# A different opening for a two-layer graph network: warm-up products, three chunks in quarters, a fifth buffer, and row statistics on another engine

**Profile.** How to read it: one execution, slowest core, us unless ns; L and a number is a source line. 1 busy time by engine, 2 the same in 40 slices (tenths; PEclk the granted TensorE clock), 3 DMA queues, 4 the chain that set the end, 5 groups by cost and what they waited for, 6 DMA issues and landing times.

```text
span 758.2 us, 9391 instructions
## 1 busy us (share of the span) xinstructions
PE 746.3 (98%) x3478; PEld 626.0 (83%) x3478; DVE 558.3 (74%) x592; ACT 324.9 (43%) x293; POOL 0.2 (0%) x4
## 2 busy tenths in 40 slices
PE   6999999999999999999999999999999999999997
PEld 5888888888888888888888888888888888888886
DVE  6999999898998989999799554735646455454545
ACT  5643634424353343533576344353442434434352
POOL 0000000000000000000000000000000000000000
PEclk9999999999999999999999999999999999999999
DMA  8944545545454464545556546465454645555420
GB/s 302 392 179 174 216 158 205 193 167 198 170 186 167 169 218 167 174 159 195 193 194 245 216 153 220 167 214 202 166 194 173 242 166 181 179 217 198 166 91 29
DMA packets 34228, 143.95 MB, mean 190 GB/s; under 512 B 8352, under 2 KB 16672, under 8 KB 18080
## 3 DMA queue, kind: packets, MB, share of 16 engines
q1 hardware_dynamic: 34064, 143.54, 52.6%
q10 hardware_dynamic: 144, 0.13, 0.1%
HBM read 139.40 MB, written 4.26 MB: 189 GB/s over the span
## 4 chain that ended last, share of the span: by engine, by line
PE 98%; DMA 1%; DVE 0%; ACT 0%; SPq 0%; issue 0%
PE gathered L652 92%; PE lin L681 6%; PE gathered L750 1%; DMA raw<-adj_t 1%; DVE stats L604 0%; DVE summed L598 0%; ACT adj_hi L319 0%; ACT done L373 0%; ACT root L368 0%; DVE done L644 0%; ACT feat_hi L318 0%; SPq L228 0%; ACT deg_part L382 0%; DVE rstd L612 0%; DVE mean_var L608 0%
## 5 line engine op out<-in xcount | busy, mean ns | idle before, releaser
L399 DVE TENSOR_TENSOR adj_lo<-raw,adj_hi 128x2048 fp32r<-128x2048 f32 x126 | 288.5, 2290 | 145.7 <-ACT adj_hi L271 144.3
L271 ACT CAST adj_hi<-raw 128x2048 fp32r<-128x2048 f32 x126 | 241.6, 1917 | 315.9 <-PE gathered L652 290.3
L652 PE MATMUL gathered<-adj_hi,feat_hi 128*128 128x512 f32 x1016 | 253.7, 391 | 6.6 <-ACT adj_hi L319 6.6
L652 PE MATMUL gathered<-adj_hi,feat_lo 128*128 128x512 f32 x1016 | 252.8, 390 | 0.0
L652 PE MATMUL gathered<-adj_lo,feat_hi 128*128 128x512 f32 x1016 | 252.8, 390 | 0.0
L652 PEld LDWEIGHTS gathered<-adj_hi,feat_hi 128*128 128x128 f32 x1016 | 190.5, 189 | 45.5 <-ACT adj_hi L319 6.6
L652 PEld LDWEIGHTS gathered<-adj_hi,feat_lo 128*128 128x128 f32 x1016 | 191.4, 188 | 39.9
L652 PEld LDWEIGHTS gathered<-adj_lo,feat_hi 128*128 128x128 f32 x1016 | 191.3, 188 | 39.8
L412 DVE TENSOR_TENSOR deg_acc<-deg_acc,raw 128x2048 f32<-128x2048 f32 x48 | 109.7, 2285 | 0.0
L278 ACT CAST gath_hi<-gathered 128x1024 fp32r (+1 forms) x15 | 15.3, 1017 | 82.4 <-PE gathered L652 82.4
L447 DVE TENSOR_TENSOR gath_lo<-gathered,gath_hi 128x1024 fp32r<-128x1024 f32 x15 | 18.1, 1209 | 34.5 <-ACT gath_hi L278 34.5
(11 more groups left out here) (58 smaller groups left out, 179.6 us busy)
## 6 DMA issues: line engine op xcount, KB each, us to landing
raw<-adj_t SPq DMA_DIRECT2D x126, 1024.0 KB, 4.8
out<-done SPq DMA_DIRECT2D x7, 512.0 KB, 3.6
rows<-x SPq DMA_DIRECT2D x6, 512.0 KB, 9.6
raw<-adj_t SPq DMA_DIRECT2D x8, 256.0 KB, 5.1
rows<-x SPq DMA_DIRECT2D x8, 128.0 KB, 4.3
done<-w_t SPq DMA_DIRECT2D x1, 512.0 KB, 12.2
deg_four<-deg_turned SPq DMA_DIRECT2D x32, 2.0 KB, 1.8
out<-done SPq DMA_DIRECT2D x3, 128.0 KB, 1.7
```

Of the source, the lines that this page charges most:

```text
L271: nc.scalar.copy(adj_hi[:, k % SPLIT, :], raw[:, k % RAW, :]).then_inc(hi_ready, 1)
L399: nc.vector.tensor_tensor(adj_lo[:, k % SPLIT, :], raw[:, k % RAW, :], adj_hi[:, k % SPLIT, :].bitcast(F32), ALU.subtract).then_inc(lo_rea ...
L652: return nc.tensor.matmul(half(gathered, parity, h, WIDE), half(feat, k * JB + j, h, P), half(adjacency, k % SPLIT, j, WIDE), start=start, ...
```

**Old kernel.**

| | before |
|---|---|
| time, median of 3 runs | 760.21 us (759.57 to 760.59) |
| the profiled execution: its time, its span | 759.96 us, 758.2 us |
| TensorE busy | 746.3 us (98%) |
| VectorE busy | 558.3 us (74%) |
| ScalarE busy | 324.9 us (43%) |
| chain of work that ended last | 98% TensorE, 1% DMA |
| TensorE's idle time with a releaser, all | 6.6 us, once, at the begin |
| 128x2048 subtraction, VectorE | 126 times, 2.290 us each |
| 128x2048 copy, ScalarE | 126 times, 1.917 us each |
| statistics, VectorE | 60 times, 0.418 us each |

**Reference program.**

```python
def L0(x, adj, W, b):                     # W is 256 x 256
    return adj @ (x @ W.T + b)            # adj is 4096 x 4096, float32

def L1(x, adj, W, b):
    dis = (adj.sum(axis=1) + 1e-8) ** -0.5
    return ((dis[:, None] * adj * dis[None, :]) @ x) @ W.T + b

x = layernorm(x + L0(x, adj, W0, b0))     # eps 1e-5, over the 256 features
x = layernorm(x + L1(x, adj, W1, b1))
```

**Patch.** The changed opening has these parts.

- TensorE multiplies a tile of ones nine times (512 columns each) before its first product of data; the results are read by nobody.
- Three chunks instead of two come in pieces. x is laid out by partition on the host; its first block is loaded by ScalarE's queue and copied to its high part by VectorE.
- A fifth buffer, `raw_more`, holds chunk 4 of row 0; chunks 5, 6, 7 take the buffers of chunks 0, 1, 2.
- VectorE's order in rows 0 and 1 is written out by hand: the degree additions of row 0 come in the order 1, 2, 5, 3, 6, and those of chunks 7 and 4 in row 1.
- In all rows but the last, sum and spread of each block are taken by ScalarE's accumulating Copy and Square (into an unused PSUM tile) and no longer by VectorE's `bn_stats` and `bn_aggr`.

```diff
-EARLY = 2
+EARLY = 3
+WARM = 9
+        raw_more = sb("raw_more", [P, JB * WIDE])
+        def raw_of(g, k):
+            if same(g, 0) and k >= RAW:
+                return raw_more[:, :] if k == RAW else raw[:, k - RAW - 1, :]
+            return raw[:, k % RAW, :]
...
 # loads
-                for q in range(EARLY * JB):
+                def load_piece(q):
                     k, j = divmod(q, JB)
-                    sp.dma_start(rows[:, q, :], x_v[k, :, j, :]).then_inc(piece_loaded[q], 16)
                     sp.dma_start(half(raw, k, j, WIDE), adj_t[0, k, :, j, :]).then_inc(piece_loaded[q], 16)
-                for k in range(EARLY, CH):
-                    sp.dma_start(rows[:, k * JB:(k + 1) * JB, :], x_v[k]).then_inc(x_loaded[k - EARLY], 16)
-                    if k >= RAW:
-                        sp.wait_ge(deg_added, max(k - RAW, 1))
-                    load_chunk(0, 0, k)
-                    if k == 5:
-                        sp.dma_start(w_raw, ...
+                load_piece(0)
+                sp.dma_start(rows[:, 1, :], x[:, 1, :]).then_inc(x_first_loaded[1], 16)
+                load_piece(1)
+                sp.dma_start(rows[:, 2:JB, :], x[:, 2:JB, :]).then_inc(x_loaded[0], 16)
+                load_piece(2)
+                load_piece(3)
+                for k in range(1, EARLY):
+                    load_x(k)
+                    for q in range(k * JB, (k + 1) * JB):
+                        load_piece(q)
+                for k in range(EARLY, RAW + 1):
+                    load_x(k)
+                    load_chunk(0, 0, k)
+                load_x(5)
+                load_x(6)
+                sp.dma_start(w_raw, ...
+                sp.wait_ge(deg_added, 1)
+                load_chunk(0, 0, 5)
+                load_x(7)
+                load_chunk(0, 0, 6)
+                sp.wait_ge(deg_added, 2)
+                load_chunk(0, 0, 7)
+                for k in range(CH):
+                    if k < RAW - 1:
+                        sp.wait_ge(deg_added, {0: 3, 1: 5, 2: 6}[k])
+                    elif k == RAW - 1:
+                        sp.wait_ge(deg_added, 4)
+                    else:
+                        sp.wait_ge(deg_added, CH - 1 + max(k - RAW, 1))
+                    load_chunk(1, 1, k)
...
 # ScalarE
+                def spreads(g, pair):
+                    blocks = range(2 * pair, 2 * pair + 2)
+                    both = slice(2 * pair, 2 * pair + 2)
+                    for b in blocks:
+                        act.wait_ge(row_summed, IB * g + b + 1)
+                        nc.scalar.activation(scrap[:, b, :], summed[:, b, :], ACT.Copy,
+                                             accum_out=total[:, b:b + 1]).then_inc(row_totalled, 1)
+                    act.wait_ge(row_totalled, IB * g + 2 * pair + 2)
+                    nc.scalar.activation(centre[:, both], total[:, both], ACT.Copy,
+                                         scale=-1.0 / F).then_inc(row_centred, 1)
+                    act.wait_ge(row_centred, IB // 2 * g + pair + 1)
+                    for b in blocks:
+                        nc.scalar.activation(scrap[:, b, :], summed[:, b, :], ACT.Square, bias=centre[:, b:b + 1],
+                                             accum_out=spread[:, b:b + 1]).then_inc(row_spread, 1)
+                act.dma_start(rows[:, 0, :], x[:, 0, :]).then_inc(x_first_loaded[0], 16)
...
 # VectorE
-                    for b in blocks:
-                        dve.wait_ge(row_summed, IB * g + b + 1)
-                        nc.vector.bn_stats(stats[:, b, :], summed[:, b, :]).then_inc(row_stats, 1)
...
+                def first_row():
+                    g = 1
+                    split_chunk(g, 0)
+                    split_gathered(0)
+                    add_degrees(0, 7)
+                    split_chunk(g, 1)
+                    add_degrees(0, 4)
+                    fold_degrees(0)
+                    split_chunk(g, 2)
+                    add_degrees(g, 1)
+                    turn_degrees(0)
+                    split_chunk(g, 3)
...
+                nc.vector.memset(gath_lo[:, 0:WIDE].bitcast(F32), 1.0).then_inc(warm_ready, 1)
+                dve.wait_ge(x_first_loaded[0], 16)
+                nc.vector.tensor_copy(feat_hi[:, 0, :], rows[:, 0, :]).then_inc(first_feat_ready, 1)
...
-                add_degrees(0, 1)
-                split_x(EARLY)
-                for k in range(EARLY, CH):
-                    split_chunk(0, k)
-                    if k > EARLY:
-                        add_degrees(0, k - 1)
-                    if k < CH - 1:
-                        split_x(k + 1)
+                split_x(3)
+                split_chunk(0, 3)
+                add_degrees(0, 1)
+                split_x(4)
+                split_chunk(0, 4)
+                add_degrees(0, 2)
+                split_x(5)
+                split_chunk(0, 5)
+                add_degrees(0, 5)
+                split_x(6)
+                split_chunk(0, 6)
+                add_degrees(0, 3)
+                split_x(7)
+                split_chunk(0, 7)
+                add_degrees(0, 6)
                 split_w(0)
                 dve.wait_ge(bias_loaded, 16)
-                row(1, 0)
+                first_row()
...
 # TensorE
+                pe.wait_ge(warm_ready, 1)
+                for _ in range(WARM):
+                    nc.tensor.matmul(lin[:, 0:2, :], gath_lo[:, 0:P], gath_lo[:, 0:WIDE], start=True, stop=True)
+                pe.wait_ge(first_feat_ready, 1)
```

More of the change, by code:

```diff
@@ L45 @@
 QUADS = P // SQUARE
-assert EARLY == SPLIT and CH % RAW == 0 and CH % SPLIT == 0 and IB == JB
+assert SPLIT <= EARLY < RAW and CH % RAW == 0 and CH % SPLIT == 0 and IB == JB
 def same(g, n):
@@ L54, in graph_layers @@
 def graph_layers(nc, x, adj_t, w_t, biases, deg_turned, out):
-    x_v = x.rearrange("(k j p) f -> k p j f", p=P, j=JB)
     out_v = out.rearrange("(r b p) f -> r p b f", p=P, b=IB)
@@ L92, in graph_layers @@
         mean_var = sb("mean_var", [P, IB, 2])
+        total = sb("total", [P, IB])
+        centre = sb("centre", [P, IB])
+        spread = sb("spread", [P, IB])
         root = sb("root", [P, 2, IB])
@@ L99, in graph_layers @@
         lin = psum("lin", [P, IB, F])
+        scrap = psum("scrap", [P, IB, F])
         raw_loaded = [sem(f"raw_loaded{s}") for s in range(RAW)]
-        x_loaded = [sem(f"x_loaded{k}") for k in range(EARLY, CH)]
+        more_loaded = sem("more_loaded")
+        x_loaded = [sem(f"x_loaded{k}") for k in range(CH)]
+        x_first_loaded = [sem(f"x_first_loaded{j}") for j in range(2)]
         piece_loaded = [sem(f"piece_loaded{q}") for q in range(EARLY * JB)]
@@ L114, in graph_layers @@
         feat_lo_ready = sem("feat_lo_ready")
+        warm_ready = sem("warm_ready")
+        first_feat_ready = sem("first_feat_ready")
         piece_hi_ready = sem("piece_hi_ready")
@@ L136, in graph_layers @@
         row_summed = sem("row_summed")
-        row_stats = sem("row_stats")
-        row_moments = sem("row_moments")
+        row_totalled = sem("row_totalled")
+        row_centred = sem("row_centred")
+        row_spread = sem("row_spread")
         root_ready = sem("root_ready")
@@ L185, in load_chunk @@
                 def load_chunk(g, row, k):
-                    sp.dma_start(raw[:, k % RAW, :].rearrange("p (j i) -> p j i", j=JB),
-                                 adj_t[row, k]).then_inc(raw_loaded[k % RAW], 16)
+                    if same(g, 0) and k == RAW:
+                        signal = more_loaded
+                    elif same(g, 0) and k > RAW:
+                        signal = raw_loaded[k - RAW - 1]
+                    else:
+                        signal = raw_loaded[k % RAW]
+                    sp.dma_start(raw_of(g, k).rearrange("p (j i) -> p j i", j=JB),
+                                 adj_t[row, k]).then_inc(signal, 16)
                 def return_degrees(g):
@@ L223, in store_row @@
                     sp.dma_start(out_v[g - ROWS], done[:, :, :]).then_inc(out_stored, 16)
-                for q in range(EARLY * JB):
+                def load_piece(q):
                     k, j = divmod(q, JB)
-                    sp.dma_start(rows[:, q, :], x_v[k, :, j, :]).then_inc(piece_loaded[q], 16)
                     sp.dma_start(half(raw, k, j, WIDE), adj_t[0, k, :, j, :]).then_inc(piece_loaded[q], 16)
-                for k in range(EARLY, CH):
-                    sp.dma_start(rows[:, k * JB:(k + 1) * JB, :], x_v[k]).then_inc(x_loaded[k - EARLY], 16)
-                    if k >= RAW:
-                        sp.wait_ge(deg_added, max(k - RAW, 1))
-                    load_chunk(0, 0, k)
-                    if k == 5:
-                        sp.dma_start(w_raw, w_t.rearrange("l p h o -> p l (h o)")).then_inc(w_loaded, 16)
-                        sp.dma_start(bias[:, :, :], biases.partition_broadcast(P)).then_inc(bias_loaded, 16)
@@ L238, in _, with load_x @@
-                with sp.Fori(1, ROWS) as g:
+                def load_x(k):
```

(119 more changed lines are left out.)

**Estimate beforehand.** The prediction took TensorE to set the end, with only the begin to shorten: 760.2 - 2.9 (begin) + 0.9 (largest wait) = 758.2 us, 8 times in 10 between 756.6 and 760.2.

**Effect.** New time over old: 1.0044, so close to no change.

The changed kernel is slower: 762.97 us (762.71 to 764.73, 6 runs) against 760.17 us (759.57 to 760.59, 6 runs), a ratio of 1.0044 (95% interval 1.0034 to 1.0053), or 2.8 us. The profiled execution took 762.71 us, with a span of 760.9 us.

A forecast was written before the change was run, and what follows sets the result against it.

The forecast's parts named there:

- What bounds the kernel: Whole kernel: TensorE sets the end, with no wait of note after its first product, so only the begin can be shortened.
- The gain at the begin, 2.9 us: Begin of the kernel: 2.0 us from the products of ones plus 0.9 us from the earlier first load and shorter chain.
- The earlier load and the shorter chain: Begin: first adjacency piece issued 0.46 us earlier, the 0.4 us copy of x out of the chain; gain 0.9 us.
- the products of ones: Begin: nine products at 1.3 to 5.2 us carry most of TensorE's half-rate stretch of about 2.6 us; gain 2.0 us.
- The waits in row 0, 0.9 us: Chunks 3 and 5: late low parts, buffers or loads take back 0.9 us, allowed for the largest wait.
- the slow pairs at the begin: Begin: six pairs of products at half rate after TensorE stood idle, 6 x 0.43, about 2.6 us.
- The strongest way to the other side: Rows 0 and 1: waits on late loads and VectorE add up to 5 us, giving 762.3 us; slower by over 0.2%: 0.13.
- VectorE's full queue: Rows 0 and 1: VectorE, busy 10.00 of 10 and 19.93 of 20 us, delivers low parts and freed buffers late.

**Why the prediction was wrong.**

Predicted were 758.2 us, 2.0 us less than before; measured were 762.97 us, 2.8 us more.

**What bounds the kernel: right.** The forecast took TensorE as what sets the end, and TensorE has no wait of note after its first product in the kernel before. After about 105 us the traces of before and after keep a constant distance (2.85 us there, 2.84 us at the end), so all of the difference arises in rows 0 and 1, and the statistics moved from VectorE to ScalarE changed nothing later. In the stretch of 100 to 700 us VectorE is busy 19.1 us less (438.73 to 419.64) and ScalarE 52.7 us more (255.46 to 308.16), both beside a TensorE that is never idle there.

**The gain at the begin, 2.9 us: right as a sum.** The earlier load and the shorter chain were put at 0.9 us, and the first product starts 0.81 us earlier (5.80 us, not 6.61); at the last quarter of chunk 0 TensorE is 3.01 us ahead in all. The split was off: the products of ones were put at 2.0 us, but in a kernel without them (and with one transfer moved in row 1) TensorE comes to that quarter only 1.56 us later than in the changed one (12.14 against 10.58 us), so 1.45 us of the lead stand without them.

**The waits in row 0, 0.9 us: right in size, in part by luck.** The forecast priced the largest of the waits on late loads and on VectorE. The lead shrinks from 3.01 to 2.13 us before chunk 4 of row 1, by 0.88 us, but this is the sum of two waits, 0.56 us at chunk 3 and 0.32 us at chunk 5, where the forecast looked for them. In the traces of the other kernels with the nine products of ones the same loss is 0.7 to 2.0 us.

**The step that failed** is that the forecast took "0.9 us for the largest of these waits" as all that goes back, and named late loads only in row 0, at chunks 3 and 5; the return of the degrees it did not look at. The wait that decided is at chunk 4 of row 1, and it is 3.24 us. **The main cause:** in both kernels the load of that chunk stands, in the one queue of transfers, behind the return of row 0's degrees, a store and four loads that begin only when VectorE has turned (transposed and summed) the degrees. VectorE's new order turns them at 68 us instead of 59.7 us. So the chunk's buffer is free at 68.06 us, but its load is issued at 71.92 us. With the turn alone (0.7 us of work) moved ahead of the subtraction of chunk 2, right behind the fold of the degrees, the kernel took 759.12 us, 3.85 us less, and faster than the kernel before (0.9986, interval 0.9976 to 0.9995), though the buffer then came free 1.4 us later.

**The second half of the loss was not thought of.** After the wait of 3.24 us TensorE ran 16 products in 5.36 us, not 3.63; from 80.0 to 83.4 us its granted clock was 0.51, the 1.2 GHz level, where the rows on either side read about 1.00. The forecast had read the slow pairs at the begin as those of a TensorE that had stood idle, but did not price a wait in the middle in the same way. With 13 products of a constant operand put into the wait, the 16 products took 3.72 us and the kernel 761.64 us, 1.3 us less.

**The strongest way to the other side** was named with 762.3 us, from waits adding up over many chunks. The size was nearly right, the way was not: it was one wait and the slow stretch behind it, so the near match with 762.97 us is luck.

**What the products of ones are worth in the end** is less than the 2.0 us forecast for them: 0.7 us with the turn moved and VectorE relieved (758.12 against 758.80 us), nothing where VectorE sets the time (761.05 against 760.92 us, with the load of chunk 4 put ahead of the return). What TensorE gains at the begin it waits for later, at chunks that land late and at VectorE: the part of the forecast that VectorE's full queue would take some back was right, and with the turn moved and half of five additions left out of row 1 the kernel got 1.0 us faster still (758.12 us, against 759.12 with the turn alone).

**What to carry to other kernels.**

When the order on one engine is redrawn, follow each result that another queue waits for, not only those of the critical engine: everything behind a wait in an in-order queue is late with it, here a load whose buffer had been free for 3.9 us. A wait of some us on TensorE can cost more than its length, 4.97 us for 3.24 us here. And a lead at the begin is worth only what the next limit leaves of it: 3.0 us at the last quarter of the first chunk became 0.9 us at the end with the turn moved, and 1.9 us with VectorE relieved as well (in a kernel that leaves out part of row 1's degrees).

**What was not expected of the hardware.**

The store of the degrees, 8 KB, landed after 1.39 us in a quiet stretch (1.84 us with the turn moved) and after 4.36 us when a load of 1 MB had been issued right ahead of it in the same queue, 4.42 us in the kernel without the products of ones at the begin: the small transfer landed about when the large one did, which takes 4.9 us. The queue held the load of chunk 4 back while it waited for the stored degrees; by the Trainium skill, "DMA: Bandwidth & Descriptors", Anatomy of one DMA (written there for transfers that GpSimd issues), waits on semaphores happen on the issuing sequencer and not in the DMA engines, and this trace agrees for SyncE's queue (free at 68.06 us, issued at 71.92 us).

The granted clock in the profile does not show every slow stretch. At the begin of the kernel before it reads 1.00 while the pairs of products start every 0.85 us in place of 0.45 (us, busy time of TensorE with count, granted clock, DMA share, GB/s):

```profile
6.60:12.30 5.70, 5.69 (x13) 1.00 1.03 336
```

In row 1 of the kernel after it reads 0.51 at the same pace (0.43 us from one product to the next). The rate is safer read from how often products start.

A sum taken by ScalarE costs a reading of its accumulator besides: an instruction of 0.19 us behind each of the 0.38 us Copy and 0.47 us Square passes over 128x256, which in part overlaps the next pass. From 100 to 700 us ScalarE was busy 52.7 us more for 52 blocks, some 1.0 us a block, where VectorE's statistics took 0.42 us and a small aggregation.
